# Attention plus mixture of experts on 8 cores: larger weight units, experts ranked by size, another stage order

**Trace summary.** The page is one execution under the profiler, slowest core; times in us unless marked ns, Lnnn a source line. Parts: engine busy times, 40 slices in busy tenths (PEclk is TensorE's granted clock), DMA queues, the critical chain, the costliest instruction groups (busy, mean ns, idle before and its releaser), DMA issues.

```text
span 2546.4 us, 32422 instructions; the slowest of 8 cores (2439.2 to 2546.4 us)
## 1 busy us (share of the span) xinstructions
PE 2043.3 (80%) x11768; PEld 1070.8 (42%) x11768; DVE 626.4 (25%) x1143; ACT 538.8 (21%) x1043; POOL 967.0 (38%) x890
## 2 busy tenths in 40 slices
PE   3998879877839766888994995959956956999896
PEld 1443434322314444555542443424432434545464
DVE  4777673567600000000000303003120000001000
ACT  1333323321112112112220302303012011231121
POOL 4331124444553455555200233002462366534550
PEclk8999999989969878999997997979987987999898
DMA  9551126666697215979995699937999221199991
GB/s 205 163 158 52 35 49 138 140 148 133 155 172 116 34 26 83 174 118 173 175 169 106 108 183 167 175 84 124 184 168 168 44 51 35 26 163 167 164 161 17
DMA packets 136328, 312.82 MB, mean 123 GB/s; under 512 B 52928, under 2 KB 56544, under 8 KB 136048
## 3 DMA queue, kind: packets, MB, share of 16 engines
q0 software_dynamic: 111280, 241.28, 57.8%
q1 hardware_dynamic: 24896, 69.48, 8.4%
HBM read 748.98 MB, written 56.62 MB: 316 GB/s over the span
## 4 chain that ended last, share of the span: by engine, by line
PE 43%; another core or an unknown queue 36%; DVE 7%; DMA 5%; issue 5%; ACT 2%; POOL 1%; DVEq 0%; SPq 0%; ACTq 0%; POOLq 0%
PE ps L1028 16%; PE ps L1006 16%; PE ps L854 3%; PE ps L871 2%; PE ps L809 2%; PE ps L975 2%; DMA out<-ye 2%; DMA wv_sb<-wv 2%; DMA b1s<-eb_pp,idb 1%; DVE x L1595 1%; ACT ktm L1769 1%; POOL ring L475 1%; DVE bst L1556 1%; DMA xsl<-cd 1%
## 5 line engine op out<-in xcount | busy, mean ns | idle before, releaser
L1006 PE MATMUL ps<-xT,ring 128*128 128x256 bf16 (+2 forms) x5632 | 825.3, 310 | 269.1 <-ACT he L1800 120.3
L1028 PE MATMUL ps<-ring,he 128*128 128x512 bf16 x3456 | 776.7, 383 | 24.4 <-issue 15.3
L1006 PEld LDWEIGHTS ps<-xT,ring 128*128 128x128 bf16 x5632 | 511.9, 103 | 579.8 <-issue 317.7
L1028 PEld LDWEIGHTS ps<-ring,he 128*128 128x128 bf16 x3456 | 337.4, 99 | 431.9 <-issue 52.2
L1800 ACT ACTIVATE he<-ps,b1s 128x256 bf16<-128x256 f32 (+2 forms) x576 | 265.4, 486 | 1151.7 <-PE ps L1006 646.1
L475 POOL DMA_INDIRECT ring<-ew1u,idx x288 | 291.0, 1010 | 417.6 <-PE ps L1006 310.2
L475 POOL DMA_INDIRECT ring<-ew2u,idx x288 | 288.6, 1002 | 303.2 <-PE ps L1028 187.9
L1632 DVE COPY xT<-ps 128x1024 bf16<-128x1024 bf16 x54 | 36.5, 690 | 995.5 <-PE ps L989 632.2
L1800 ACT ACTIVATE he<-ps,b_sb 128x512 bf16<-128x512 f32 x128 | 88.0, 687 | 392.2 <-PE ps L1006 392.2
L555 POOL TENSOR_TENSOR ksum<-ksum,ktm 128x1024 f32<-128x1024 f32 x31 | 69.6, 2245 | 230.9 <-DVE ktm L1481 229.5
L1653 DVE SCALAR_TENSOR_TENSOR ye<-ps,b2s 128x512 f32<-128x512 f32 x76 | 48.6, 685 | 395.8 <-PE ps L1028 246.9
(11 more groups left out here) (198 smaller groups left out, 1243.9 us busy)
## 6 DMA issues: line engine op xcount, KB each, us to landing
xt<-xs SPq DMA_DIRECT2D x32, 512.0 KB, 4.1
ring<-f1u POOLq DMA_DIRECT2D x32, 512.0 KB
ring<-f2u POOLq DMA_DIRECT2D x32, 512.0 KB
out<-xt SPq DMA_DIRECT2D x16, 512.0 KB, 5.2
xr<-xs SPq DMA_DIRECT2D x16, 512.0 KB, 5.2
x1d<-x SPq DMA_DIRECT2D x16, 512.0 KB, 3.7
ye<-x1d SPq DMA_DIRECT2D x16, 512.0 KB
out<-ye POOLq DMA_DIRECT2D x16, 512.0 KB
```

Of the source, the lines that this page charges most:

```text
L1006: ins = t.matmul(m.ps[b][:, 0:w], wt[:, o:o + 128], m.xT[:, c * 512:c * 512 + w], start=(c == 0), stop=(c == KC - 1))
L1028: ins = t.matmul(m.ps[ys[blk]][:], m.he[:, o:o + 128], wt[:, (c % 4) * 512:(c % 4 + 1) * 512], start=(c == 0), stop=(c == FFC - 1))
```

**Old kernel.**

- measured time, median of 3 runs: 2522.9 us (2517.94 to 2524.78)
- the profiled execution: span of its slowest core (core 3), which is its time: 2546.4 us
- spans of the 8 cores: 2439.2 to 2546.4 us
- TensorE busy: 2043.3 us (80%)
- VectorE / ScalarE / GpSimd busy: 626.4 / 538.8 / 967.0 us
- TensorE busy and idle, 0 to 700 us: 564 and 136 us
- TensorE busy and idle, from 700 us on: 1480 and 366 us
- queue q0 (GpSimd's transfers): 241.28 MB, 57.8% of 16 engines' span
- queue q1 (SyncE's transfers): 69.48 MB, 8.4%

**Computes.**

```python
# x: (4, 4096, 1024) f32; 16 heads of 64; 8 experts, each W1 1024x4096, W2 4096x1024
def attn(x):                                   # x is already normalized
    Q = elu(x @ Wq + bq) + 1; K = elu(x @ Wk + bk) + 1; V = x @ Wv + bv     # per head
    KV = einsum('nshd,nshm->nhmd', K, V)       # sums over the 4096 tokens of a sequence
    Z = 1 / (einsum('nlhd,nhd->nlh', Q, K.sum(1)) + 1e-6)
    x = layer_norm(x + einsum('nlhd,nhmd,nlh->nlhm', Q, KV, Z) @ Wo + bo, g1, beta1)
    return layer_norm(x + relu(x @ W1 + b1) @ W2 + b2, g2, beta2)

def ffn(x):                                    # experts h and h+1 (mod 8) of each token
    h = mod(int(x[:, 0] + x[:, 1]), 8)
    return sum over e in (h, (h + 1) % 8) of 0.5 * (relu(x @ eW1[e] + eb1[e]) @ eW2[e] + eb2[e])

xn = _layernorm(x)
out = x + attn(xn) + ffn(xn)
```

**Change tried.**

- A weight unit has 8 KB a partition instead of 4: 16 units to an expert, and half as many transfers, waits and semaphores. The first stage streams its units through 5 places instead of 8 smaller ones, and four units of the second stage are loaded during attention.
- On the chip the four experts of each parity are ranked by their number of blocks (`vector_route`). Slots are dealt out from the largest expert on, the largest is rounded up to a whole pair of blocks where the parity has at most 18, and an expert's slots stand side by side in a new order of stages.
- Inside a stage GpSimd issues the gather of the next slot's bias first, then the scatter of the stage before, then the units. Rows of a stage are loaded block by block into four places as each comes free, for FEED stages too.
- Each of the 16 groups from the fourth on computes two query chunks, instead of 3, 3, 2, 0 in turn.
- 1/z is exp(-ln(z + eps)) on ScalarE instead of an addition and a reciprocal on VectorE; the denominator matmuls fill 128 columns instead of 16, and 1/z has two buffers.
- The output starts as a copy of x from DRAM to DRAM. xn + bo is computed once in the first phase (GpSimd adds bo) and stored, and read back in attention, where GpSimd adds nothing any more; b2 of the dense layer comes in by one matmul per block and half, beta2 by the experts' second bias. There are four x buffers instead of six and four x1 buffers instead of three.

```diff
-STAGES = ((A, 0, 0), (A, 0, 1), (C, 0, 1), (C, 0, 2), (B, 0, 0), (B, 0, 1), (B, 0, 2), (B, 0, 3),
-          (FEED, 0, 0), (FEED, 0, 1), (C, 0, 0), (FEED, 0, 2), (FEED, 0, 3),
-          (C, 1, 0), (A, 1, 0), (C, 1, 1), (C, 1, 2), (B, 1, 0), (A, 1, 1), (B, 1, 1), (B, 1, 2),
-          (B, 1, 3))
+STAGES = ((A, 0, 0), (B, 0, 2), (B, 0, 3), (B, 1, 2), (B, 1, 3), (B, 0, 0), (B, 0, 1), (A, 0, 1),
+          (C, 1, 2), (A, 1, 0), (B, 1, 0), (B, 1, 1), (A, 1, 1), (C, 0, 0), (C, 0, 1),
+          (FEED, 0, 0), (FEED, 0, 1), (C, 1, 0), (C, 1, 1), (FEED, 0, 2), (FEED, 0, 3), (C, 0, 2))
...
-STREAM = 8
+NU = 16
+STREAM = 5
...
 def gpsimd_unit(m, g, k, u):
...
     elif k == 1:
-        if u == 0:
-            g.wait_ge(m.v_mm, NG)
-            g.wait_ge(m.q_elu, NQ)
-        if u == 2:
-            g.wait_ge(m.at_mm, 2 * NBLK)
-        if u == 14:
+        if u < 4:
+            g.wait_ge(m.at_mm, 8 * (u + 1))
+        elif u == 4:
+            g.wait_ge(m.l1_bf, NBLK)
...
 def gpsimd_stage(m, g, k):
-    for u in range(32):
+    slot_next = k + 1 < NST and not is_feed(k + 1)
+    if slot_next:
+        gpsimd_b1(m, g, k + 1)
+    if not is_feed(k - 1):
+        gpsimd_scatter(m, g, k - 1)
+    if slot_next:
+        gpsimd_b2_in(m, g, k + 1)
+    for u in range(NU):
         if loads_weights(k + 1):
             gpsimd_unit(m, g, k + 1, u)
-        if u in (7, 15) and k and is_feed(k - 1):
-            gpsimd_add_rows(m, g, k - 1, u // 8 * 2)
-            gpsimd_add_rows(m, g, k - 1, u // 8 * 2 + 1)
-        if u == 15 and k + 1 < NST and not is_feed(k + 1):
-            gpsimd_b1(m, g, k + 1)
-            gpsimd_b2_in(m, g, k + 1)
-        if u == 22 and k + 2 < NST and not is_feed(k + 2):
+        if u in (3, 7) and is_feed(k - 1):
+            gpsimd_add_rows(m, g, k - 1, u // 4 * 2)
+            gpsimd_add_rows(m, g, k - 1, u // 4 * 2 + 1)
+        if u == 11 and k + 2 < NST and not is_feed(k + 2):
             gpsimd_rows(m, g, k + 2)
...
+def sync_feed_rows(m, y, k):
+    f = STAGES[k][2]
+    for blk in range(4):
+        n = blocks_before(k) + blk
+        j = row_at(k, blk)
+        r = (f * 4 + blk) * 128
+        y.wait_ge(m.xsl_tr, n - 3)
+        y.dma_start(out=m.xsl[:, j * D:(j + 1) * D],
+                    in_=m.cd[r:r + 128, :]).then_inc(m.c_in[j], 16)
...
 def q_chunks(g):
...
-    tt, j = divmod(g - 4, 4)
-    return tuple(tt * KC + n for n in ((0, 1, 2), (3, 4, 5), (6, 7), ())[j])
+    return (2 * (g - 4), 2 * (g - 4) + 1)
...
-def vector_den(m, v, own, tt):
-    v.wait_ge(m.den_mm, tt + 1)
-    own.mark(v.tensor_scalar(m.ps[4][0:16, :], m.ps[4][0:16, :], EPS_ATTN, None, op0=OP.add))
...
-        ins = v.reciprocal(m.zbf[:], m.ps[4][0:16, :])
...
+def scalar_z(m, a, own, tt):
+    b = m.ps[DEN_BANK[tt]]
+    a.wait_ge(m.den_mm, tt + 1)
...
+    own.mark(a.activation(b[:], b[:], AF.Ln, bias=m.bv_sb[:, KC:KC + 1]))
+    own.settle(a)
+    a.activation(m.zbf[tt % 2][:], b[:], AF.Exp, scale=-1.0).then_inc(m.den_inv, 1)
...
+def sync_copy(m, y, i):
+    r = i * (TOWN // NCOPY)
+    e = r + TOWN // NCOPY
+    y.dma_start(out=m.out[r:e, :], in_=m.xs[r:e, :]).then_inc(m.out_in, 16)
```

More of the change, by code:

```diff
@@ L74, in blocks_before, with first_of_feed @@
     return sum(blocks_of(i) for i in range(k))
-def rows_in(k):
-    return sum(16 * blocks_of(i) for i in range(k + 1) if not is_feed(i))
 def loads_weights(k):
     return k < NST and not (is_feed(k) and is_feed(k - 1))
-STREAM = 8
+def first_of_feed(k):
+    return is_feed(k) and not is_feed(k - 1)
+NU = 16
+STREAM = 5
+LAST_OF = (15, 11, 12, 13, 14)
 def place(k, u):
-    return u % STREAM if k == 0 else (u + STREAM) % 32
+    if k == 0:
+        return u % STREAM
+    return u + STREAM if u < NU - STREAM else (1, 2, 3, 4, 0)[u - (NU - STREAM)]
 def unit_count(k, u):
@@ L97, in unit_count, with row_at, row_loads @@
         return 16 * (u // STREAM + 1)
-    before = 32 // STREAM if place(k, u) < STREAM else 0
+    p = place(k, u)
+    before = len([j for j in range(NU) if place(0, j) == p]) if p < STREAM else 0
     return 16 * (before + sum(loads_weights(i) for i in range(1, k + 1)))
 def unit_used(m, k, u):
-    if u < 16:
-        return m.eh_mm, k * FFC + 2 * u + 2
-    return m.ey_mm, k * 16 + (u - 16) + 1
+    if u < 8:
+        return m.eh_mm, k * FFC + 4 * u + 4
+    return m.ey_mm, k * 8 + (u - 8) + 1
+def row_at(k, blk):
+    return (blocks_before(k) + blk) % 4
+def row_loads(k, blk):
+    return 1 + len([1 for i in range(k + 1) for b in range(blocks_of(i) if i < k else blk)
+                    if is_feed(i) == is_feed(k) and row_at(i, b) == row_at(k, blk)])
 def ye_at(k, blk):
@@ L341, in sems @@
         self.wo_in = al("wo_in")
+        self.e2_in = al("e2_in")
         self.zt_rdy = al("zt_rdy")
         self.spare_in = al("spare_in")
-        self.x_in = [al(f"x_in{i}") for i in range(6)]
+        self.out_in = al("out_in")
+        self.x_in = [al(f"x_in{i}") for i in range(4)]
         self.st_v = al("st_v")
@@ L349, in sems @@
         self.xn_st = [al(f"xn_st{i}") for i in range(4)]
+        self.xf_rdy = al("xf_rdy")
         self.xb_rdy = al("xb_rdy")
-        self.xb_st = [al(f"xb_st{i}") for i in range(6)]
+        self.xb_st = [al(f"xb_st{i}") for i in range(4)]
         self.xn_tr = al("xn_tr")
@@ L386, in sems @@
         self.row1_in = al("row1_in")
-        self.xr_in = [al("xr_in0"), al("xr_in1")]
-        self.xr_n = al("xr_n")
-        self.xr_b = al("xr_b")
+        self.xr_in = [al(f"xr_in{i}") for i in range(3)]
         self.l1_add = al("l1_add")
@@ L394, in sems @@
         self.l1_bf = al("l1_bf")
-        self.x1_b = al("x1_b")
         self.c_st = [al(f"c_st{i}") for i in range(2)]
[L397 to L401, removed]
+        self.x1_st = [al(f"x1_st{i}") for i in range(4)]
+        self.w_in = [al(f"w_in{i}") for i in range(NU)]
+        self.xsl_in = [al(f"xsl_in{i}") for i in range(4)]
+        self.c_in = [al(f"c_in{i}") for i in range(4)]
         self.xsl_tr = al("xsl_tr")
@@ L680, in sync_xb_store @@
 def sync_xb_store(m, y, g):
-    s = g % 6
+    s = g % 4
     y.wait_ge(m.xb_rdy, g + 1)
-    y.dma_start(out=m.out[g * 128:(g + 1) * 128, :], in_=m.xt[s][:]).then_inc(m.xb_st[s], 16)
+    y.dma_start(out=m.xrd[g * 128:(g + 1) * 128, :], in_=m.xt[s][:]).then_inc(m.xb_st[s], 16)
 def sync_spare(m, y):
     y.wait_ge(m.zt_rdy, 1)
-    for i in range(4):
+    for i in range(NSPARE):
         r = TOWN + i * 128
@@ L726, in sync_program @@
     y.dma_start(out=m.b1_sb[:], in_=m.b1_pp).then_inc(m.sp_c, 16)
+    sync_x(m, y, 2)
+    sync_x(m, y, 3)
+    y.dma_start(out=m.bo[:], in_=m.bo_rows).then_inc(m.bo_in, 16)
     y.dma_start(out=m.cv[:], in_=m.cv_c).then_inc(m.sp_c, 16)
-    y.dma_start(out=m.beta2[:], in_=m.beta2_rows).then_inc(m.beta2_in, 16)
-    for g in range(2, 6):
-        sync_x(m, y, g)
-    for g in range(NG - 6):
+    y.dma_start(out=m.b2f[:], in_=m.b2_pad).then_inc(m.b2f_in, 16)
+    y.dma_start(out=m.eb2_t[:], in_=m.eb2).then_inc(m.eb2_in, 16)
+    y.dma_start(out=m.be2_t[:], in_=m.beta2_8).then_inc(m.eb2_in, 16)
+    for g in range(NG - 4):
         if g < NGOWN:
@@ L746, in sync_program @@
     y.wait_ge(m.xn_rdy, NG)
+    for j in range(4):
+        y.wait_ge(m.xb_st[j], 16 * (NGOWN // 4))
     for blk in range(NBLK):
-        if blk >= 2:
-            y.wait_ge(m.l1_add, 2 * (blk - 1))
-        y.dma_start(out=m.xr[blk % 2][:],
-                    in_=m.xs[blk * 128:(blk + 1) * 128, :]).then_inc(m.xr_in[blk % 2], 16)
         if blk >= 3:
-            sync_stores(m, y, blk - 3)
-    for blk in range(NBLK - 3, NBLK):
+            y.wait_ge(m.l1_add, 2 * (blk - 2))
+        y.dma_start(out=m.xr[blk % 3][:],
+                    in_=m.xrd[blk * 128:(blk + 1) * 128, :]).then_inc(m.xr_in[blk % 3], 16)
+        if blk >= 4:
+            sync_stores(m, y, blk - 4)
+    for blk in range(NBLK - 4, NBLK):
         sync_stores(m, y, blk)
@@ L852, in tensor_k @@
     for k in range(KC):
+        if g == 0 and k % 4 == 0:
+            t.wait_ge(m.wk_in[k // 4], 16 * (KC // 2))
         for hh in range(2):
@@ L1009, in tensor_chunk, with tensor_feed_bias @@
     bk.emptied(b, m.eh_rl, k * FFC + n + 1)
+def tensor_feed_bias(m, t, bk, k, half, ys):
+    if half == 0 and first_of_feed(k):
+        t.wait_ge(m.b2c_rdy, 1)
+        t.wait_ge(m.sel_in, 16)
+    for blk in range(4):
+        bk.claim(t, ys[blk])
+        t.matmul(m.ps[ys[blk]][:], m.sel[:, half * 128:(half + 1) * 128], m.b2c[:],
+                 start=True, stop=False)
 def tensor_piece(m, t, bk, k, a, ys):
@@ L1259, in vector_route @@
         own.settle(v)
+        own.mark(v.scalar_tensor_tensor(key, n_c, 4.0, cv[:, CV_J3:CV_J3 + 8], op0=OP.mult,
+                                        op1=OP.add))
+        own.settle(v)
+        c4 = m.cmp[:, 128:160].rearrange("p (par j i) -> p par j i", par=2, i=4)
+        for par in range(2):
+            h = slice(4 * par, 4 * par + 4)
+            own.mark(v.tensor_tensor(c4[:, par], bc(key[:, h], [128, 4, 4], 1),
```

(60 more changed lines are left out.)

621 lines of the change are left out of this document (349 added, 272 removed).

**Forecast.** Behind attention the kernel should be bound by TensorE. From 2523 us it took off 275 (idle time), 35 (clock) and 15 (first 700 us), giving 2198, and added 17 for what is new: 2215 us, range 2120 to 2330.

**Outcome.** Change in run time: -11.4%.

| | before | after |
|---|---|---|
| measured time, median | 2523.8 us (4 runs) | 2235.6 us (4 runs) |
| ratio of the times | | 0.886, 95% interval 0.8843 to 0.8877 |
| span of the profiled execution, slowest core | 2546.4 us (core 3) | 2229.8 us (core 0) |
| spans of the 8 cores | 2439.2 to 2546.4 us | 2201.4 to 2229.8 us |
| TensorE busy | 80% | 89% |

In some executions the four cores of one die (0 to 3, or 4 to 7) show a lower granted clock than the others and take some per cent longer; ratios and the times of experiments leave such executions out where nothing else is said, but the profiled one of the kernel before is of that kind (median of cores 0 to 3 2524.4 us at a clock of 0.910, of cores 4 to 7 2460.8 us at 0.917).

What follows compares the result with a forecast made beforehand.

Steps and rivals of the forecast that it cites:

- 17 us set aside: Whole kernel: 17 us added for what is new, table loads of ScalarE and four x buffers instead of six.
- Idle time behind attention: Behind attention: TensorE's idle time falls from 366 to about 90 us, saving 275 us.
- What the issues cost: One-block stages with skipped loads: 28 GpSimd instructions at 1.8 us, 32 units 57 us; 16 units take 29 us a stage.
- The bias gather: Behind attention: 104 us of TensorE's waits for ScalarE's chunks, read as waits for the late bias gather, now issued first.
- Feed rows: FEED stages: 66 us of waits for rows issued late behind saturated queues; the change loads them ahead, block by block.
- Order: Behind attention: the change puts wide stages where an expert is loaded; the loads stay about as many; no separate size.
- Clock: Idle stretches showed low clocks, 0.69 from 900 to 950 us; busier ones should give back 35 us.
- Ahead of stage 1: First 700 us: even spread of query chunks and 1/z off VectorE, waits of 5 and 33 us, give some 15 us.
- The rival: Experts split badly on one core, seven new 45 us waits; larger units starve attention's stream; about 2545 us; slower given 0.03.

**Why the prediction was right, and where its steps were off.**

The prediction said 2215 us with a range of 2120 to 2330 and a gain of about 308 us. The measured time is 2235.6 us, 11.4% below 2523.8. The main cause is that behind attention TensorE waits far less, because GpSimd asks for the small transfers earlier and has fewer units to issue (101 us with these two edits alone) and because loads stand under longer stages (63 to 70 us lost with the old grouping): what its 21 stages take over their bare work fell from 452 to 176 us on the slowest core, 238 us of that idle time and 38 us work at a higher clock. The further 39 us of the 317 between the profiled executions lie ahead of them. That the total came out close is luck in part: the idle time was put too high, and the part ahead of the stages too low, with 17 us set aside that were hardly spent. Stages are named by their entry in `STAGES`, A01 for (A, 0, 1) and F00 for (FEED, 0, 0).

**Idle time behind attention (275 us forecast, 238 found).** The mechanism, TensorE short of work because of GpSimd's late gathers and backlog of issues and because of loads under short stages, was right; the term was 37 us too high on the slowest cores and 60 to 85 us on cores 5 and 7, where the idle time fell from 300 to 110 and from 324 to 109 us. Of the 176 us over bare work that are left on core 0, 40 are in the second stage, 53 in F00 and F02, and 37 in the six one-block stages.

**How the gain divides.** With the 8 KB units and the early bias gathers alone, in the old order with the old routing, the kernel took 2407 us, 4.0% or some 101 us less than before. Taking both out of the changed kernel instead made it 69 us slower, or 90 us by the ratios to the kernel before. With the stages grouped as of old and everything else new, it took 2299 us, 63 us more, or 70 us by the ratios. So going from before to after, about 101 us come with the issue stream and 63 to 70 us with the order of the stages. In between lie some 120 us; between the two traces that frame them 29 us are a stage 0 that ends earlier (671 to 642 us), 29 us a shorter second stage (A01 from 52 to 23 us over its work, with four units loaded during attention) and 41 us F00, behind a one-block stage whose load is now skipped. These three are read from the traces; no run separates them.

**What the issues cost: the step that was misread.** The prediction took 28 instructions in 50 us for 1.8 us an issue, so 57 us for the 32 units of a skipped load, and held this to be what stretches a one-block stage. An issue takes 0.99 us and 0.27 us to the next, so 32 take 40 us; the 1.8 us hold pauses of GpSimd too. And the issues do not stretch the stage they fall in: on cores 4, 5 and 7 of the kernel before itself, one-block stages with all 32 small units skipped took 29 to 36 us, near their 28.5 us of work. The number of issues is a debt that falls due later: GpSimd got 21 and 27 instructions off in C01 and C02 of core 7, issued the first unit of the next real load 42 us after the stage that should have covered it began, and the two-block stage B01 took 78 to 86 us instead of 56. The 54 and 66 us that core 3 showed for the same stages come with many short stops of ScalarE that only the cores of one die have in that execution; what ends them is not in the profile, and the cause stays open. It is not the bias gather: with the gathers moved ahead of the small units and nothing else changed, the one-block stages took 47 to 75 us on cores 4, 5 and 7 and 29 to 30 us on cores 1 to 3. It does depend on the small units: with units of twice the size and nothing else changed, the same stages took 32 to 44 us on cores 4, 5 and 7. The early gathers alone gained 20 to 30 us, the larger units alone 84, and both 101.

**The bias gather.** That TensorE's waits for ScalarE's chunks were waits for this gather was read right in kind, though not from the core that was looked at. Of the 104 us on core 3, only the 27.8 us of A10 and some of the 11.8 us of B12 stand behind a gather; most of the rest is the short stops. On core 7 TensorE waited 162.4 us for ScalarE, which waited 464.7 us for 11 gathers. After the change it is 0.3 us there and 14.3 us on core 0. With the old issue stream in the new order TensorE waits 57.1 us on core 7 again, in 5 waits. With the gathers alone moved ahead, 40 and 42 us were left on cores 2 and 3, but the waits for W1 units stood at 69 and 67 us, against 17 to 19 us before. With the larger units as well, core 2 had 36 us and 20 us left of the two.

**A wait that was left out.** Before the change TensorE waited 43.7 us on core 3 and 53.4 on core 7, in F02 and A10 above all, for VectorE to write out the one-block stage in front. VectorE waited in turn until the rows of F01 and F03 had been added to the output, a small transfer that GpSimd had issued between the weight units for F02 and A10. With the old grouping of stages and everything else new TensorE's wait is 49.4 us, in the changed kernel 3.8 us: it comes with the order, and makes up 46 of the 63 to 70 us that the old grouping cost.

**Feed rows.** The prediction expected the waits for them (66 us) to go because they are loaded ahead, block by block. They fell only to 43 us, and with the rows asked for as late as before the kernel was no slower (ratio 0.8861 against 0.886). SyncE asks for them late because it stands for 104 us in front of them, waiting for a small scatter that GpSimd queued behind the whole load of F00. F00 and F02 are 25 and 28 us over their work behind two one-block stages, and were 49 and 58 over before; of the 58 us 25.3 were the wait for VectorE. That the rest became shorter because the load now ends earlier relative to the stage is argued from the traces and not tested. A request on SyncE's own queue is held up beside a busy GpSimd queue too, but for less: three requests for the rows of a block, from 1828.8 us on, while 194 GB/s moved in all at a DMA share of 1.00, landed in 25.8 and 29.9 us where the trace has the landing, and four with GpSimd's queue empty, from 1694.4 us on, in some 6. The scatter in GpSimd's queue took 82 us. The Trainium skill, "DMA: Bandwidth & Descriptors", section "Queues, rings and completion order", says that each DMA engine takes turns between the queue rows that have work. These times agree with it.

**Order.** The prediction put it among the causes without a price. Two loads moved from under a stage of 111 us to one of 56 cost 39 us, or 57 by the ratios to the kernel before; the old grouping cost 63 to 70 us, with the wait for VectorE in it. The loads themselves stayed the same, as forecast: 241.8 MB on GpSimd's queue against 241.3. The second stage keeps 26 us of idle time, as forecast (20 to 30).

**Clock (35 us forecast, 38 found).** Behind attention TensorE's busy time over the bare work fell from 96 to 58 us on the slowest cores. It was busy at half the full clock (1.2 of 2.4 GHz) for 129 us before and for 55 after. On cores 5 and 7 the same part fell by 3 and 9 us only (54 to 51 and 54 to 45), so most of the 38 us belong to the die that had the lower clock before. The granted clock of the 8 cores, idle time included, rose from 0.907 to 0.922 to 0.952 to 0.964.

**Ahead of stage 1 (15 us forecast, 39 found).** The first expert matmul comes 5 us earlier, at 424 instead of 429 us; the other 34 us are attention's. There the waits of TensorE for scaled queries and for the reciprocal, 33 and 5 us, fell to 0.3 us, with 8 us at the output. It seems that the term should have been the whole wait and not 40% of it, since TensorE does attention and the first expert in one program order; no run tested it. The 17 us set aside for table loads and for four x buffers instead of six were an estimate that no row stands behind. Of the buffers a little shows: up to 75 us the chain that ended last runs through the stores of xn + bo, 6 to 16 us each, which free them, and TensorE is busy 54 us of the first 100 instead of 58. No wait for a table load shows.

**The rival.** A badly split expert that puts seven new waits of 45 us into one core did not come: the spans of the 8 cores lie within 28 us of each other, where they were 107 us apart. Nor did the larger units starve the stream beside attention: up to 700 us TensorE waited 1.7 us for a weight unit. The 2545 us given for it are 15 us more than 2215 plus seven times 45, and these 15 have no price behind them.

**What to carry to other kernels.**

When one engine issues all transfers in program order, look for the small transfer that stands behind the big ones. Here TensorE waited 149 to 163 us for bias gathers behind weight units on three cores, and 44 to 53 us for rows added to the output; a scatter behind a load still costs 20 and 23 us. Before crediting a wait to the number of issues, move only the small transfer, and look at the backlog of issues to see where it really falls due. Read a stage on cores of both dies before naming its cause: here the same stage of the same kernel took 30 us on one and 54 on the other, and comparing one core number of two runs would have credited that to the edit. Put each load under the longest stage of work ahead of it and keep the rest skipped; the price of a load under a stage that is too short can be counted from the trace, and one run met it.

**What the runs showed of the hardware.**

- The size of the units did not change the rate of a load: 166 to 179 GB/s with 4 KB a partition (DMA share 1.02 to 1.04), 168 to 177 GB/s with 8 KB (1.01 to 1.02). A load of an expert takes some 95 to 100 us either way.
- A transfer whose row is out of bounds moves nothing but costs GpSimd as much as one that loads: 0.99 us and 0.3 us to the next, also with rows of twice the size.
- A scatter of 512 KB issued behind 16 units of 1 MB on GpSimd's queue landed 82 us after its issue. Rows asked for on SyncE's queue landed in 26 to 30 us beside a busy GpSimd queue, and in some 6 us with that queue empty.
- With 32 small skipped transfers in a one-block stage, ScalarE and TensorE stop for some microseconds many times on the cores of one die (44 to 54 us for C01 before, 29 to 30 on the other die); the cause is open.
